# A Mamba-like block on 8 cores: xi loaded two steps ahead, the norms' inverse root on ScalarE

## The chip, the cores and the metric

The kernel runs on the 8 cores of one Trainium2 chip. Each core handles 2 of the 16 images and shares nothing with the others. The time is the device time of the slowest core, in microseconds (us). Engines are named as in the profile: PE (TensorE; PEld its weight loads), DVE (VectorE), ACT (ScalarE), POOL (GpSimd) and SP (SyncE, which here only issues DMAs).

## What is computed

x is (16, 128, 64, 64) in float32. Cut to what matters:

```
h  = silu(dwconv3x3(fc1 x))                       # 128 -> 256 channels, per image
xi, z = split(in_proj h); xi = silu(xi)
# per direction k (forward, reversed) over the 4096 positions l:
dt, B, C = split(x_proj[k] xi)                    # 16, 16, 16 rows
dt = softplus(dt_proj[k] dt + dt_b[k])
hs = hs * exp(dt * A) + dt * xi * B               # 16 states per channel
y_k = sum over states(hs * C) + D[k] * xi
y  = y_forward + y_reversed
y  = layernorm_channels(y) * silu(z)              # norm 1: (y - mean) / sqrt(var + 1e-6) * w + b
y  = layernorm_channels(out_proj y)               # norm 2
out = fc2 y + x
```

## The kernel before

Each core walks through 32 **steps**, s = 16 b + 8 k + w: image b, direction k, window w of 512 positions. A step has 16 **slots** n, one for each state, and each engine's program is written out by hand, slot by slot; semaphores tie them together. For each state DVE makes u = dtx * B for both halves of the 256 channels (`make_u`, L1327, into PSUM) and scans (L1334, h), with the decay exp(dt * A) from ACT (L1025). POOL multiplies h by C (L1446, hc), and PE transposes and adds hc into y_bank (L600). For two to four states in a step the work is **swapped**: ACT writes the decay into u_bank (L1045) and POOL makes u (L1433, into the buffer named decay), which relieves DVE. B and C come back from DRAM as rows that stand on all partitions: bc_rows, two states per DMA of 1 MB, issued by ACT's queue (L993) four slots before their use. `keep_carry` (L1039) saves the last column of h for the next window.

In step s the next step is prepared too: PE's `low_ranks(s+1)` (L634) in slot 1 multiplies xi by the small weights low_w into pre_bank; ACT copies the result (`copy_low`, L977, low_rows) and stores B and C; PE projects dt (L644), ACT does `dt_linear` (L1007, L1008) and `dt_softplus` (L1014 Exp, L1016 Ln), POOL adds and multiplies by xi (L1418, L1428, dtx). `low_ranks` waits for the xi window (semaphore s_xi_in) and, where the step before made new xi values, for `silu_xi` (L939, xi_out), which ACT runs in slot 0 between two table loads and which empties pre_bank. ACT's loads of function tables are written out: one set for Silu, one for Exp and Ln, and the latter is active everywhere but around the Silu calls.

xi and z are computed once per image, ahead of the steps and beside them (`early` and `late` units of half a window), and stored in DRAM. For steps 0 to 7 xi is made in place; from step DIRECT = 8 on, `load_window` brings it back from DRAM into xi0 or xi1 by the parity of the step.

In direction 1 the window of y is complete, and is post-processed in the two steps that follow: norm 1 (index 0; `total_y`, then statistics, `normalize`, `affine1`, POOL's `gate` with z), out_proj, norm 2 (index 1), transposes, fc2, x added, `finish_out`. `post1` and `post2` say which of the two lies in a step: norm 1 in steps 9 to 16, norm 2 in steps 10 to 17, and for image 1 from 25 on and after the last step. The variance comes either from DVE (bn_stats, bn_aggr; ACT's `moments_out`, L1110 and L1111) or from ACT (`sum_squares`, L1097 to L1104). POOL takes the inverse root (`inverse_root`, L1400, a power of -0.5; called in POOL's slots 7 and 10) and multiplies it by minus the mean (L1403, shift); ACT's `normalize` (L1118) waits for that.

SP works its DMAs off in the order of the program and stops at the first whose semaphores aren't there. In step s: `load_window(s+1)`, then z, x, the halo of the next unit, the stores of xi_out and z_out, and last the store of the result, which waits for `finish_out` in slot 12. `load_window` issues xi (L518) and then always the three small weights of the direction, low_w, dt_w and dt_b (L503 to L505).

## Time and profile before

| | |
|---|---|
| median of 3 runs | 1863.85 us (1861.37 to 1871.79) |
| profiled execution | 1861.65 us |
| its span, slowest core (core 2) | 1859.9 us |
| spans of all cores | 1849.0 to 1859.9 us |
| busy on core 2: DVE, POOL, PE, ACT | 1724.8, 1640.9, 1421.1, 1350.7 us |
| instructions on core 2 | 22886 |

The span goes from a core's first instruction to its last; the time of an execution holds what lies around it too. A trace row gives busy time of an engine and the idle time just ahead of it, with the instruction or DMA that ended that. Idle time of an engine that others don't wait for costs nothing. Such a releaser is inferred; "issue" stands where the trace shows none.

### The profile page before, as it was taken

The numbers are of one execution on the slowest core, as the hardware profiler recorded it, in microseconds if no ns is written. First come the engines' busy times: TensorE is split into PE (matmuls) and PEld (weight loads), VectorE is DVE, ScalarE is ACT, GpSimd is POOL, SyncE is SP. The second block draws the span as 40 slices with busy tenths as digits, with TensorE's granted clock in tenths as the row PEclk, the third lists the DMA queues.
The fourth block names the chain that finished last, engine by engine and source line by source line (L and its number), as shares of the span: only waits on it lengthen the run. The fifth ranks groups of instructions, "written<-read, shape, count | busy, mean of one in ns | idle before, by whom it ended". The sixth has DMA issues, their size and how long they took to land. (4 is left out here: it accounts for less than half of the span.)

```text
span 1859.9 us, 22886 instructions; the slowest of 8 cores (1849.0 to 1859.9 us)
## 1 busy us (share of the span) xinstructions
PE 1421.1 (76%) x7012; PEld 1077.6 (58%) x7012; DVE 1724.8 (93%) x1968; ACT 1350.7 (73%) x2500; POOL 1640.9 (88%) x830
## 2 busy tenths in 40 slices
PE   5899998887778877787877777866666776776665
PEld 4687776675566655565655655644444554554553
DVE  1779999999999989999999999999999999999991
ACT  2777788887677788887878767675555678777763
POOL 0388999999999999998999999999999999999982
PEclk9988889998788899998989888776656687887786
DMA  3654555566564565655656455554455445564431
GB/s 85 204 155 186 180 187 185 167 193 208 192 202 169 170 207 162 208 184 174 211 188 199 165 186 205 187 184 172 164 177 199 157 169 195 189 202 175 169 129 34
DMA packets 111646, 328.90 MB, mean 177 GB/s; under 512 B 44982, under 2 KB 62608, under 8 KB 78756
## 3 DMA queue, kind: packets, MB, share of 16 engines
q10 hardware_dynamic: 38912, 270.55, 42.2%
q1 hardware_dynamic: 72612, 56.90, 10.7%
q8 instruction: 55, 0.90, 0.2%
q14 instruction: 67, 0.55, 0.1%
HBM read 304.35 MB, written 23.07 MB: 176 GB/s over the span
## 5 line engine op out<-in xcount | busy, mean ns | idle before, releaser
L1446 POOL TENSOR_TENSOR hc<-h,bc_rows 128x1024 f32<-128x1024 f32 x512 | 1203.7, 2365 | 163.1 <-DVE h L1334 138.4
L1334 DVE TENSOR_TENSOR_SCAN h<-decay,carry,u_bank 128x512 f32<-128x512 f32 x726 | 886.4, 1263 | 3.6 <-ACT carry L1039 3.6
L600 PE MATMUL y_bank<-ident,hc 128*128 128x128 f32 x4096 | 663.5, 318 | 245.0 <-POOL hc L1446 216.3
L600 PEld LDWEIGHTS y_bank<-ident,hc 128*128 128x128 f32 x4096 | 560.4, 165 | 414.7 <-POOL hc L1446 314.6
L1025 ACT ACTIVATE decay<-dt,A 128x512 f32<-128x512 f32 x836 | 554.0, 715 | 114.7 <-DVE h L1334 88.1
L1327 DVE TENSOR_TENSOR u_bank<-dtx_bank,bc_rows 128x512 f32<-128x512 f32 x836 | 531.4, 681 | 1.7 <-ACT dtx_bank L999 1.7
L1334 DVE TENSOR_TENSOR_SCAN h<-u_bank,carry,decay 128x512 f32<-128x512 f32 x170 | 207.6, 1263 | 22.2 <-issue 15.2
L1433 POOL TENSOR_TENSOR decay<-dtx,bc_rows 128x1024 f32<-128x1024 f32 x94 | 222.6, 2368 | 2.3 <-DMA bc_rows<-bc_scratch 2.3
L1045 ACT ACTIVATE u_bank<-dt,A 128x512 f32<-128x512 f32 x188 | 128.0, 688 | 90.6 <-DVE h L1334 89.9
L610 PE MATMUL post_bank<-x_halo,conv_w 128*128 128x256 f32 x504 | 136.4, 422 | 14.4 <-ACT xi L939 11.4
L1334 DVE TENSOR_TENSOR_SCAN h<-decay,u_bank 128x512 f32<-128x512 f32 x110 | 127.7, 1202 | 11.6 <-ACT carry L1039 11.1
L610 PE MATMUL pre_bank<-x_halo,conv_w 128*128 128x256 f32 x504 | 128.3, 397 | 2.4 <-DMA x_halo<-in_x 2.4
L634 PE MATMUL pre_bank<-xi,low_w 128*48 128x512 f32 x128 | 84.1, 794 | 56.3 <-DMA dt_b<-in_dt_b 31.0
L610 PEld LDWEIGHTS post_bank<-x_halo,conv_w 128*128 128x128 f32 x504 | 102.9, 214 | 30.2 <-issue 15.7
L610 PEld LDWEIGHTS pre_bank<-x_halo,conv_w 128*128 128x128 f32 x504 | 96.1, 202 | 15.5 <-DMA x_halo<-in_x 3.5
L644 PE MATMUL pre_bank<-low_rows,dt_w 16*128 16x512 f32 x126 | 86.7, 773 | 4.0 <-ACT dt_lin L1008 4.0
L1007 ACT ACTIVATE dt_exp<-pre_bank,dt_b 128x512 f32<-128x512 f32 x63 | 43.4, 689 | 57.8 <-PE pre_bank L644 57.6
L1428 POOL TENSOR_TENSOR dtx<-dt,xi 128x512 f32<-128x512 f32 x62 | 79.4, 1281 | 0.0
L1418 POOL TENSOR_TENSOR dt<-dt_exp,dt_lin 128x512 f32<-128x512 f32 x62 | 79.3, 1278 | 0.0
L600 PE MATMUL post_bank<-ident,o 128*128 128x128 f32 x116 | 27.2, 380 | 59.5 <-ACT o L1118 57.8
L634 PEld LDWEIGHTS pre_bank<-xi,low_w 128*48 128x48 f32 x128 | 16.5, 153 | 95.0 <-issue 57.2
L697 PE MATMUL post_bank<-out_w,gated 128*128 128x256 f32 x232 | 65.1, 409 | 4.5 <-ACT o L1082 4.3
(163 smaller groups left out, 1529.5 us busy)
## 6 DMA issues: line engine op xcount, KB each, us to landing
bc_rows<-bc_scratch ACTq DMA_DIRECT2D x256, 1024.0 KB, 5.2
xi<-xi_scratch SPq DMA_DIRECT2D x24, 512.0 KB, 6.1
z_in<-z_scratch SPq DMA_DIRECT2D x16, 512.0 KB, 6.1
z_scratch<-z_out SPq DMA_DIRECT2D x29, 256.0 KB, 6.0
xi_scratch<-xi SPq DMA_DIRECT2D x16, 256.0 KB, 3.0
xi_scratch<-xi_out SPq DMA_DIRECT2D x16, 256.0 KB, 5.9
x_in<-in_x SPq DMA_DIRECT2D x16, 256.0 KB, 6.7
out<-result SPq DMA_DIRECT2D x16, 256.0 KB, 2.1
```

The costliest lines, as they stand in the source:

```text
L600: return mm(out, in_, ident[:, :], is_transpose=True, start=start, stop=True, skip_group_check=True)
L610: last = mm(out, conv_w[:, tap, a * P:(a + 1) * P], x_halo[par][:, dy:dy + ROWS, dx:dx + W], start=(tap == 0), stop=False)
L634: last = mm(pre_bank[0:LOW, :], low_w[:, c, :], xi[par][:, c, :], start=(c == 0), stop=(c == HALVES - 1))
L644: mm(pre_bank[:, :], dt_w[:, a * P:(a + 1) * P], low_rows[0:RANK, :], start=True, stop=True).then_inc(s_dtp, 1)
L1025: last = run(decay[:, n % RING, a, :], dt[s % 2][:, a, :], ACT.Exp, scale=A[:, s // WINS % DIRS, a, n:n + 1])
L1045: run(u_bank[a][:, :], dt[s % 2][:, a, :], ACT.Exp, scale=A[:, s // WINS % DIRS, a, n:n + 1]).then_inc(s_sdecay, 1)
L1327: V.tensor_tensor(u_bank[a][:, :], dtx_bank[a][:, :], bc_rows[:, n % C_RING, 0, :], ALU.mult).then_inc(done, 1)
L1334: V.tensor_tensor_scan(h[:, n % RING, a, way], rows[0], rows[1], 0.0 if st.fresh else carry[:, n, a:a + 1], ALU.mult, ALU.add).then_inc(do ...
L1418: G.tensor_tensor(dt[par][:, a, :], dt_exp[:, a, :], dt_lin[:, a, :], ALU.add).then_inc(s_dt, 1)
L1428: G.tensor_tensor(dtx[:, a, :], dt[par][:, a, :], xi[par][:, a, :], ALU.mult).then_inc(s_dtx, 1)
L1433: G.tensor_tensor(decay[:, n % RING, :, :], dtx[:, :, :], bc_rows[:, n % C_RING, 0, :].rearrange("p (a n) -> p a n", a=1).broadcast_to((P, ...
L1446: G.tensor_tensor(hc[:, n % RING, :, :], h[:, n % RING, :, :], bc_rows[:, n % C_RING, 1, :].rearrange("p (a n) -> p a n", a=1).broadcast_t ...
```

## The change

Three things:

1. `load_window` for step s+2 is called in step s, behind the stores of xi_out and z_out and ahead of the store of the result. It waits for low_ranks(s+1), the dtx of step s, the xi stored in DRAM, and in direction 1 the skip term of step s, which reads the same buffer.
2. The weights of the direction are loaded only where it changes (s+2 a multiple of 8), ahead of xi.
3. rstd is computed on ACT as exp(-0.5 * ln(var + eps)); POOL keeps only the product with minus the mean. `minus_half` is gone. The mean is negated first, then Ln and Exp follow.

```
 def xi_in_count(s):
-    return 48 if s < DIRECT else 48 + 64 * (s - DIRECT + 1)
+    return 48 * (s // WINS + 1) + 16 * max(s - DIRECT + 1, 0)
...
-            def load_window(s1, b, k, win, par, skips=0):
+            def load_window(s1, b, k, win, skips):
                 src = xi_dram[b, :, :, win * WIN:(win + 1) * WIN]
-                stored = 16 * (b * PRES + 2 * win + 2)
                 wait(sp, s_skip, skips)
-                wait(sp, s_xi_st, stored)
-                wait(sp, s_dtx, 2 * (s1 - 1))
-                wait(sp, s_low, s1 - 1)
-                wait(sp, s_lin, 2 * s1)
-                sp.dma_start(xi[par][:, :, :], src).then_inc(s_xi_in, 16)
-                load_directions_weights(k)
+                wait(sp, s_xi_st, 16 * (b * PRES + 2 * win + 2))
+                wait(sp, s_dtx, HALVES * (s1 - 1))
+                wait(sp, s_low, s1)
+                if s1 % WINS == 0:
+                    wait(sp, s_lin, HALVES * s1)
+                    load_directions_weights(k)
+                sp.dma_start(xi[s1 % 2][:, :, :], src).then_inc(s_xi_in, 16)
...
             def step(st):
                 b, k, w, s = st.b, st.k, st.w, st.s
-                skips = b * WINS + k * w
-                if not st.last and s + 1 >= DIRECT:
-                    k1, w1 = divmod((s + 1) % STEPS, WINS)
-                    load_window(s + 1, (s + 1) // STEPS, k1, w1 if k1 == 0 else WINS - 1 - w1, (s + 1) % 2, skips)
...
+                s2 = s + 2
+                if DIRECT <= s2 < IMAGES * STEPS:
+                    b2, k2, w2 = s2 // STEPS, s2 // WINS % DIRS, s2 % WINS
+                    load_window(s2, b2, k2, w2 if k2 == 0 else WINS - 1 - w2, b * WINS + k * (w + 1))
                 if st.post2:
                     store_out(st.p2, st.p2 // WINS, WINS - 1 - st.p2 % WINS)
...
+            def inverse_root(i, variance, p, scale):
+                run(var_log[i][:, :], variance, ACT.Ln, bias=eps[:, 0:1], scale=scale).then_inc(s_log[i], 1)
+                act.wait_ge(s_log[i], p + 1)
+                run(rstd[i][:, :], var_log[i][:, :], ACT.Exp, scale=-0.5).then_inc(s_rstd[i], 1)
...
-                run(var_eps[i][:, :], squares[i][:, :], ACT.Identity, bias=eps[:, 0:1], scale=1.0 / INNER).then_inc(s_ve[i], 1)
+                inverse_root(i, squares[i][:, :], p, 1.0 / INNER)
...
-                run(var_eps[i][:, :], moments[i][:, :, 1], ACT.Identity, bias=eps[:, 0:1]).then_inc(s_ve[i], 1)
                 run(negated[i][:, :], moments[i][:, :, 0], ACT.Copy, scale=-1.0).then_inc(s_neg[i], 1)
+                inverse_root(i, moments[i][:, :, 1], p, 1.0)
...
-            def inverse_root(i, p):
-                pool.wait_ge(s_ve[i], p + 1)
-                wait(pool, s_norm[i], p)
-                G.tensor_tensor(rstd[i][:, :], var_eps[i][:, :], minus_half[:, :], ALU.pow).then_inc(s_rstd[i], 1)
+            def shift_of(i, p):
                 pool.wait_ge(s_neg[i], p + 1)
                 pool.wait_ge(s_rstd[i], p + 1)
+                wait(pool, s_norm[i], p)
                 G.tensor_tensor(shift[i][:, :], negated[i][:, :], rstd[i][:, :], ALU.mult).then_inc(s_shift[i], 1)
```

How this moves SP's DMAs, in the program order around step 11 (out_0 is the result, L541 and L538; the waits in brackets are the semaphores' names). Before, from the store of step 10's result to that of step 11, with the load of xi for step 12 first:

```order
L541 DMA out_0<-result 128x512 [waits result_ready]
L518 DMA xi0<-xi_scratch 128x2x512 [waits low_ranks_ready,dtx_ready,dt_positive_part_ready,xi_stored,skip_ready]
L503 DMA low_w<-in_low_w 128x2x48
L504 DMA dt_w<-in_dt_w_t 16x256
L505 DMA dt_b<-in_dt_b 128x2
L528 DMA z_in<-z_scratch 128x2x512 [waits z_stored,gated_ready]
L535 DMA x_in<-in_x 128x512 [waits fc2_ready]
L489 DMA x_halo0<-in_x 128x2x64 [waits conv_ready]
L489 DMA x_halo0<-in_x 128x4x64
L497 DMA xi_scratch<-xi_out 256x1x256 [waits xi_ready]
L499 DMA z_scratch<-z_out 256x1x256 [waits z_ready]
L541 DMA out_0<-result 128x512 [waits result_ready]
```

The change, from step 10's result to step 11's, with the load of xi for step 13 ahead of the latter:

```order
L538 DMA out_0<-result 128x512 [waits result_ready]
L525 DMA z_in<-z_scratch 128x2x512 [waits z_stored,gated_ready]
L532 DMA x_in<-in_x 128x512 [waits fc2_ready]
L488 DMA x_halo0<-in_x 128x2x64 [waits conv_ready]
L488 DMA x_halo0<-in_x 128x4x64
L496 DMA xi_scratch<-xi_out 256x1x256 [waits xi_ready]
L498 DMA z_scratch<-z_out 256x1x256 [waits z_ready]
L516 DMA xi1<-xi_scratch 128x2x512 [waits dtx_ready,low_ranks_ready,xi_stored,skip_ready]
L538 DMA out_0<-result 128x512 [waits result_ready]
```

The load of xi no longer stands behind the store that waits for slot 12, and the three weights are gone from the step.

ACT around norm 2 of a window whose moments DVE makes, in slots 8 and 9. Before:

```order
L1045 ACTIVATE u_bank0<-dt1,A 128x512 [waits h_ready]
L1110 ACTIVATE var_eps1<-moments1,eps 128x4 [waits norm2_shift,norm2_moments]
L1111 ACTIVATE negated1<-moments1 128x4
L1039 COPY carry<-h 128x4 [waits h_ready]
L1118 ACTIVATE o<-o,shift1,rstd1 128x256 [waits norm2_shift]
```

The change:

```order
L1042 ACTIVATE u_bank0<-dt1,A 128x512 [waits h_ready]
L1114 ACTIVATE negated1<-moments1 128x4 [waits norm2_shift,norm2_moments]
L1092 ACTIVATE var_log1<-moments1,eps 128x4
L1094 ACTIVATE rstd1<-var_log1 128x4 [waits norm2_variance_log]
L1036 COPY carry<-h 128x4 [waits h_ready]
L1122 ACTIVATE o<-o,shift1,rstd1 128x256 [waits norm2_shift]
```

One instruction more stands ahead of the carry, and it waits for the one before it. On POOL the power (L1400) is gone, and the shift (L1404) waits for the mean and for rstd, both of ACT.

## Rows read from the trace of the kernel before

**Rows 1.** The page, busy time, share of the span and instructions.
```profile
PE 1421.1 (76%) x7012; PEld 1077.6 (58%) x7012; DVE 1724.8 (93%) x1968; ACT 1350.7 (73%) x2500; POOL 1640.9 (88%) x830
```
**Rows 2.** Windows, core 2: length, busy PE, PEld, DVE, ACT, POOL, clock, DMA share, GB/s.
```profile
607.30:1069.10 461.80, 366.03 (x1935) 274.61 (x1936) 435.38 (x526) 374.14 (x726) 432.35 (x231) 0.92 0.57 186
...
724.70:780.60 55.90, 43.28 (x248) 32.31 (x248) 54.83 (x68) 48.29 (x97) 53.18 (x29) 1.00 0.62 192
953.50:1013.00 59.50, 44.70 (x232) 32.52 (x232) 51.86 (x66) 48.34 (x94) 55.96 (x31) 0.91 0.57 185
1013.00:1069.10 56.10, 43.81 (x215) 32.76 (x216) 53.76 (x66) 40.94 (x72) 54.78 (x29) 0.88 0.56 190
...
1597.50:1652.00 54.50, 39.42 (x194) 28.25 (x194) 54.39 (x62) 43.45 (x101) 51.84 (x29) 0.78 0.55 188
```
**Rows 3.** Waits of PE, core 2, 600 to 1080: us in total, times, longest.
```profile
PE pre_bank L634 <- DMA dt_b<-in_dt_b: 29.4, 7, 6.8
```
**Rows 4.** Timeline, core 2, steps 11 and 12: start, us, instruction, idle before it.
```profile
660.77 1.19 SPq L505 DMA_DIRECT2D dt_b<-in_dt_b  x1
...
665.26 0.84 ACT L939 ACTIVATE xi_out<-pre_bank,in_b 128x256 f32<-128x256 f32 x2
...
670.10 3.40 PE L634 MATMUL pre_bank<-xi,low_w 128*48 128x512 f32 x4 [6.83 <-DMA dt_b<-in_dt_b]
...
673.54 0.58 ACT L977 COPY low_rows<-pre_bank 48x512 f32<-48x512 f32 x1 [3.98 <-PE pre_bank L634]
...
680.47 1.30 ACT L1045 ACTIVATE u_bank<-dt,A 128x512 f32<-128x512 f32 x2
...
681.35 2.46 DVE L1334 TENSOR_TENSOR_SCAN h<-u_bank,carry,decay 128x512 f32<-128x512 f32 x2 [3.29 <-POOL decay L1433]
...
726.10 1.89 PE L634 MATMUL pre_bank<-xi,low_w 128*48 128x512 f32 x4 [2.92 <-DMA dt_b<-in_dt_b]
```
**Rows 5.** Windows of core 2 and then core 3, columns as above.
```profile
core 2: us, PE busy (x) PEld busy (x) DVE busy (x) ACT busy (x) POOL busy (x), PEclk, DMA share, GB/s
600.00:1080.00 480.00, 377.97 (x2005) 283.15 (x2006) 453.58 (x546) 388.70 (x750) 450.55 (x240) 0.92 0.57 188
...
core 3: us, PE busy (x) PEld busy (x) DVE busy (x) ACT busy (x) POOL busy (x), PEclk, DMA share, GB/s
600.00:1080.00 480.00, 388.89 (x2046) 291.03 (x2045) 466.73 (x560) 398.25 (x764) 462.37 (x245) 0.91 0.60 192
```
**Rows 6.** Waits of PE, core 3, 600 to 1080.
```profile
PE pre_bank L634 <- DMA dt_b<-in_dt_b: 9.9, 4, 2.8
```
**Rows 7.** Landing of bc_rows (L993), then of xi (L518), core 2.
```profile
DMA to landing us min/median/max: 4.2/5.2/10.7
...
DMA to landing us min/median/max: 3.9/6.1/9.0
```
**Rows 8.** Instructions of L1400 and L1111, core 2: ns min, median, max.
```profile
L1400 POOL TENSOR_TENSOR rstd<-var_eps,minus_half x32: 1000/1014/1048, 592.1 to 1846.9; 128x4 f32<-128x4 f32 x32
...
L1111 ACT ACTIVATE negated<-moments x11: 188/189/193, 639.4 to 1846.7; 128x4 f32<-128x4 f32 x11
```
**Rows 9.** Groups by line: busy us, mean ns, idle before; then one timeline row, step 10.
```profile
L1016 ACT ACTIVATE dt_exp<-dt_exp 128x1024 f32<-128x1024 f32 x32 | 33.9, 1059 | 1.0
...
L1234 ACT ACT_TABLE_LOAD x21 | 26.9, 1283 | 0.4
...
635.04 1.34 ACT L1025 ACTIVATE decay<-dt,A 128x512 f32<-128x512 f32 x2 [0.89 <-DVE h L1334]
```
**Rows 10.** Timeline, core 2, tail: norm 1 of the last window.
```profile
1824.69 0.30 ACT L1110 ACTIVATE var_eps<-moments,eps 128x4 f32<-128x4 f32 x1 [0.84 <-DVE moments L1318]
...
1826.45 2.07 ACT L1118 ACTIVATE yt<-yt,shift,rstd 128x256 f32<-128x256 f32 x4 [1.37 <-POOL shift L1403]
```
**Rows 11.** Cores: span and clock.
```profile
core 3: 1851.0 us, clock 0.827
```
**Rows 12.** Timeline, core 2, step 16; then waits of POOL over the span.
```profile
955.28 0.84 ACT L939 ACTIVATE xi_out<-pre_bank,in_b 128x256 f32<-128x256 f32 x2
...
POOL decay L1433 <- DMA bc_rows<-bc_scratch: 2.3, 3, 1.2
```

More of the change, by code:

```diff
@@ L286, in build @@
         fc2_b = sb("fc2_b", [P, 1])
-        minus_half = sb("minus_half", [P, BLOCKS])
         eps = sb("eps", [P, 1])
@@ L323, in build @@
         shift = [sb(f"shift{i}", [P, BLOCKS]) for i in range(2)]
-        var_eps = [sb(f"var_eps{i}", [P, BLOCKS]) for i in range(2)]
+        var_log = [sb(f"var_log{i}", [P, BLOCKS]) for i in range(2)]
         negated = [sb(f"negated{i}", [P, BLOCKS]) for i in range(2)]
@@ L420, in build @@
         s_mom = [sem("norm1_moments"), sem("norm2_moments")]
-        s_ve = [sem("norm1_var_eps"), sem("norm2_var_eps")]
+        s_log = [sem("norm1_variance_log"), sem("norm2_variance_log")]
         s_rstd = [sem("norm1_rstd"), sem("norm2_rstd")]
@@ L459, in build @@
         ]
-        SETUP_DVE = 7
+        SETUP_DVE = 6
         block = ctx.enter_context(nc.Block())
@@ L1270, in _ @@
             V.memset(ones[:, :], 1.0).then_inc(s_setup_dve, 1)
-            V.memset(minus_half[:, :], -0.5).then_inc(s_setup_dve, 1)
             V.memset(eps[:, :], EPS).then_inc(s_setup_dve, 1)
@@ L1451, in step @@
                     if st.post2 and n == 7:
-                        inverse_root(1, st.p2)
+                        shift_of(1, st.p2)
                     if st.post1 and n == 10:
-                        inverse_root(0, st.p1)
+                        shift_of(0, st.p1)
                     first_dt = 10 if st.first else 8
@@ L1468, in _ @@
             gate(end - 2, 1)
-            inverse_root(0, end - 1)
-            inverse_root(1, end - 2)
+            shift_of(0, end - 1)
+            shift_of(1, end - 2)
             gate(end - 1, 0)
             gate(end - 1, 1)
-            inverse_root(1, end - 1)
+            shift_of(1, end - 1)
 def in_parts(rows):
```

## The prediction

> **What bounds the kernel now.** The page first [rows 1]: VectorE (DVE) is busy for 1724.8 of 1859.9 us, GpSimd (POOL) for 1640.9. An average over 32 steps says little, so I cut the span into steps (each begins with its first scan) and read busy time in them [rows 2]. The reader is to see two kinds. In image 1, direction 1 (row 1597.50) DVE is busy 54.39 of 54.5 us: only less DVE work would shorten such a step. Steps 10 to 17 together (row 607.30) last 461.8 us and hold 435.4 of DVE work: core 2 has 26.4 us of idle DVE there, and what the change can win between start and tail lies there.
>
> Why these steps wait: PE's list of waits [rows 3] shows low_ranks (L634), the first matmul of the next step's dt, B and C, waiting 29.4 us in 7 waits for `dt_b`, the last of the four DMAs that load_window issues. Step 11 shows one [rows 4], from 665.0 on: SyncE (SP), which had to store step 10's result first, issues dt_b at 660.77; low_ranks starts at 670.10, 5.1 us into the step, after 6.83 us of waiting. ScalarE (ACT), in order, waits 3.98 us for it before low_rows, all behind is late, the swapped decay of state 4 (u_bank, L1045) comes at 680.47, and the scan sits 3.29 us. Its row names a POOL decay as releaser; ACT's first half ended at 680.47 + 0.69 = 681.16, 0.2 before the scan, so I put it down to ACT. In step 12 low_ranks waited 2.92 us too, but began 1.4 us into its step; DVE lost 55.9 - 54.83 = 1.07 us [rows 2, 4]. So DVE's idle time follows the start of low_ranks, above a floor of about 1 us that has another cause.
>
> How low that floor is, core 3 tells [rows 5, 6]. Its low_ranks waited 9.9 us for the DMA, never over 2.8, and in 600 to 1080 its DVE was busy 466.73 of 480 us, core 2's 453.58: 13.3 idle against 26.4.
>
> **The change, part by part.**
>
> *xi two steps ahead.* By the order of instructions the load for step s+2 stands in step s, behind z, x, halo, xi_out and z_out and ahead of the result's store; it waits for low_ranks(s+1) and, in direction 1, for skip(s), both of slots 1 to 4. It lands within 9.0 us [rows 7]; low_ranks(s+2) comes some 40 us later (a step of 55.9 less four of its 16 slots). All waits of L634 for DMA should go. But PE then meets the wait that the DMA hid: low_ranks also needs silu_xi to have emptied pre_bank, and in step 11 that row ends at 665.26 + 0.84 = 666.1 [rows 4]. So low_ranks moves from 5.1 to 1.1 us, and in step 12 by 0.3 only. I take what core 3 shows as what remains: 26.4 - 13.3 = **13.1 us** less for core 2. The ends are 0, if DVE idles for other causes, and 26.4, all of it.
>
> What moves with it: 63 weight DMAs vanish (25 sets of three become 4); they cost SP's time alone, 0. Behind the new waits on SP stands only the store of the result, which waits for slot 12 anyway, some 28 us later: 0; without that cover the next z and x would come late, and through them the gate and fc2. The xi load moves among z, x, halo and two stores. It could delay bc_rows, which is issued four slots (4 x 3.5 = 14 us) before its use and lands in 5.2, at worst 10.7 us [rows 7]: 0, with 3 us of cover at worst.
>
> *The power leaves POOL.* 32 times 1014 ns [rows 8] go, and the hop between power and shift: 1.15 us each; the shift stays. POOL's time counts only where it is the bound: step 16 (55.96 busy of 59.5 us, two roots) and step 17 (54.78 of 56.1, one) [rows 2]. That is 3.4 us at most; POOL also stands idle there, so I take **1.5 us**. The ends are 0 and 9: 3.4, and at most 1 us in each of steps 10 to 15, as step 12's idle time.
>
> *ACT gets it.* Before: one Identity for eps, 0.30 us [rows 10]. After: Ln with a bias tile, Exp without one, between the 0.19 of the Copy without bias [rows 8] and 0.30, and ACT's wait for itself, 1.0 us over 32 in dt_softplus [rows 9]. That is 32 x 0.3 = 10 us more for ACT. Cover: behind the norm of slot 7 ACT waits 0.89 us for DVE [rows 9]. So 0; if the cover is gone, the 16 norms of steps 9 to 17 cost up to 4.8. POOL now waits for the end of Exp, 0.4 us later than for var_eps, and has 0.20 instead of 1.35 us to do then: the shift comes 0.7 us sooner.
>
> Tables: dt_softplus runs Exp and Ln with 1.0 us of idle time in 32 pairs, while a table load takes 1283 ns [rows 9]; by the order of instructions there are 121 loads before and after. So 0. The Trainium skill ("ScalarE: Activation LUTs", Table sets) says that the set natural_log_exp_and_others holds exp and ln, so one load serves both, and that a switch of sets costs some 2.7 us; by that price 64 switches would add an estimated 170 us to ACT. The trace agrees with the first: no load stands between the two.
>
> *Tail.* Three norms lie one behind the other on the last chain. From var_eps to normalize is 1824.69 to 1826.45, 1.76 us [rows 10]; after: negated and Ln 0.4, Exp 0.3, shift 0.20, two hops 0.15, some 1.05. Three times 0.7: **2.1 us**, ends 0 and 3.
>
> *Sum.* Core 2: 1859.9 - 13.1 - 1.5 - 2.1 = 1843.2. But the time is that of the slowest core, and core 3 took 1851.0 [rows 11] although it hardly suffered from late DMAs: it gets the 1.5 and 2.1 alone, 1847.4. The profiled execution took 1861.65, 1.75 more than its longest span: 1849.15, so **1849 us**, 12.7 below its own execution. That execution stands 2.2 below the median of the three runs, 1863.85; I keep 1849 against it (14.9 less, 0.8%), since how late a DMA lands, which should spread the runs today, is what goes.
>
> **The rivals.** A measurement can tell about 0.5% from no change: 1854.5 and 1873.2 are the bounds.
>
> A, the forecast.
>
> B, the wait is replaced. Low_ranks still waits for silu_xi, and in step 16 that ends at 955.28 + 0.84 = 956.1 [rows 12], 2.6 us into the step. The floor (carry and swapped Exp on ACT) may grow where ACT has 0.3 us more per norm. If half of the 13.1 comes back: 1849 + 6.5 = 1855.5, no change. For: ACT is at 48.3 of 55.9 us in step 12 [rows 2]. Against: core 3 has this very wait and idles 13.3.
>
> C, more. POOL made the floor: with 1.15 us less per root it closes, 9 instead of 1.5: 1849.15 - 7.5 = 1841.5. For: POOL is at 53.2 of 55.9 us in step 12. Against: ACT came last in step 11.
>
> D, slower. xi, 512 KB, follows z, x, halo and two stores within some 5 us and holds up bc_rows. It decides from 14 us of landing on, instead of 10.7; each us beyond stands on DVE in 24 loads: at 1.0 us the bound of 1873.2 is reached, at 2 us 1849 + 48 = 1897. For: bc_rows is already waited for at times, 2.3 us on POOL [rows 12]. Against: today xi meets bc_rows too, and the worst landing keeps 3 us. The Trainium skill ("DMA: Bandwidth & Descriptors", Issuing engines are not separate DMA queues) says that DMAs issued by different engines run on the same 16 DMA engines and interleave. By that rule SP's load cannot be kept apart from ACT's bc_rows wherever it stands; the spread of 4.2 to 10.7 us in rows 7 agrees.
>
> That the change doesn't load earlier is excluded by the order of instructions.
>
> **How the numbers follow.** A 0.60, B 0.27, C 0.08, D 0.05. A reaches from 1844 to a little above 1854.5 (0.04 of its 0.60): faster is 0.56 + 0.08 = 0.64. Slower is D's 0.05 and 0.01 of B, together 0.06. The rest, 0.30, is the same. The range goes from 1840, below C, to 1861, B with two late starting cores as cores 2 and 3 now: about 0.1 is left out on either side.
>
> **What would show it.** Right: no wait of L634 for a DMA in steps 11 to 17; low_ranks 0.7 to 2.7 us into each step, waiting for xi_out; DVE idle 10 to 15 us in those 480 us on every core; no rstd row on POOL, Ln and Exp rows of 0.2 to 0.3 us on ACT; 1.05 us from Ln to normalize in the tail; steps 18 to 30 as now. Wrong: 20 us of idle DVE with low_ranks early; longer gaps that ACT ends; bc_rows landing above 14 us; cores whose spans lie as far apart as now.

## The result, and the profile after

The changed kernel takes 1857.74 us (median of 15 runs, 1853.07 to 1863.92) against 1864.9 (15 runs, 1856.83 to 1877.12) for the one before: ratio 0.9958, interval 0.9939 to 0.9976. That is 0.4% less, within what the prediction called no change. It had forecast 1849 us and "faster". 1857.7 lies inside its range, and 8.7 us above its number.

The profiled execution took 1861.12 us. The slowest core is core 2, as before:

```profile
core 2: 1859.3 us, clock 0.795
...
core 5: 1842.2 us, clock 0.846
...
die 0 (median of its cores): 1853.4 us, clock 0.806
die 1 (median of its cores): 1840.2 us, clock 0.846
```

The page, busy time:

```profile
PE 1466.9 (79%) x7012; PEld 1111.1 (60%) x7012; DVE 1725.4 (93%) x1967; ACT 1356.1 (73%) x2532; POOL 1608.8 (87%) x798
```

POOL lost 32 instructions and 32.1 us, ACT got 32 and 5.4 us; DVE has the same work as in [rows 1]. Waits of the first matmul of low_ranks (now L631), core 2, 600 to 1080 us (us in total, times, longest), and the start of step 11, which now begins at 667.94:

```profile
PE pre_bank L631 <- ACT xi_out L936: 23.8, 8, 4.8
```

```profile
667.76 0.84 ACT L936 ACTIVATE xi_out<-pre_bank,in_b 128x256 f32<-128x256 f32 x2
...
668.65 3.39 PE L631 MATMUL pre_bank<-xi,low_w 128*48 128x512 f32 x4 [2.59 <-ACT xi_out L936]
...
672.08 0.58 ACT L974 COPY low_rows<-pre_bank 48x512 f32<-48x512 f32 x1
```

The 29.4 us of waiting for dt_b [rows 3] are gone. Low_ranks starts 0.7 us into the step instead of 5.1 [rows 4], and now waits for xi_out, as forecast. DVE idles 9.5 to 14.8 us in 600 to 1080, depending on the core, 26.4 on core 2 before [rows 5].

To see where the time went I cut every core's span at its first scans, as the prediction did for core 2. Mean over the eight cores, in us; the last stretch runs from the first scan of step 31 to the last DVE instruction, and some 13 us of other work follow it. "Again" is a second profiled execution of the changed kernel; the others are told below.

| | before | after | again | load only | root only | hybrid |
|---|---|---|---|---|---|---|
| start to step 9 | 602.9 | 606.0 | 605.8 | 601.7 | 602.6 | 601.7 |
| steps 10 to 17 | 458.5 | 446.0 | 444.3 | 450.7 | 448.6 | 444.8 |
| steps 18 to 23 | 313.1 | 313.5 | 313.9 | 313.3 | 313.1 | 313.6 |
| steps 24 to 30 | 379.0 | 383.9 | 383.9 | 378.8 | 382.1 | 378.8 |
| step 31 on | 85.6 | 84.3 | 84.5 | 85.3 | 84.7 | 84.0 |

Steps 10 to 17 got 12.5 us shorter. Steps 24 to 30, where the prediction saw no change, got 4.8 longer. Most of the spread in the first row is a lower granted clock on some cores in steps 0 to 2, which the last section shows; it is there in nine of the fourteen profiled executions, the one of the kernel before included (its cores 2 and 3). The cores without it average 601.1, 601.5 and 601.7 us in before, after and again, so I compare by stretch.

### The profile page after: what moved, and what is told of

It is laid out like the page before. It is cut to its first block and busy times, and to the rows that moved or that the text cites. A ratio compares the mean times of both kernels' runs of the same rounds, so it can differ in the third digit from the quotient of the medians.

```text
span 1859.3 us, 22791 instructions; the slowest of 8 cores (1835.1 to 1859.3 us)
## 1 busy us (share of the span) xinstructions
PE 1466.9 (79%) x7012; PEld 1111.1 (60%) x7012; DVE 1725.4 (93%) x1967; ACT 1356.1 (73%) x2532; POOL 1608.8 (87%) x798
## 5 line engine op out<-in xcount | busy, mean ns | idle before, releaser
L597 PE MATMUL y_bank<-ident,hc 128*128 128x128 f32 x4096 | 677.8, 322 | 248.2 <-POOL hc L1447 213.6
L597 PEld LDWEIGHTS y_bank<-ident,hc 128*128 128x128 f32 x4096 | 573.4, 167 | 422.4 <-POOL hc L1447 304.1
L1434 POOL TENSOR_TENSOR decay<-dtx,bc_rows 128x1024 f32<-128x1024 f32 x94 | 222.0, 2362 | 17.3 <-DMA bc_rows<-bc_scratch 17.3
L1042 ACT ACTIVATE u_bank<-dt,A 128x512 f32<-128x512 f32 x188 | 127.3, 687 | 78.6 <-DVE h L1337 78.3
L607 PE MATMUL post_bank<-x_halo,conv_w 128*128 128x256 f32 x504 | 141.9, 436 | 6.7 <-ACT xi L936 5.6
L607 PE MATMUL pre_bank<-x_halo,conv_w 128*128 128x256 f32 x504 | 132.5, 407 | 7.1 <-DMA x_halo<-in_x 7.1
L631 PE MATMUL pre_bank<-xi,low_w 128*48 128x512 f32 x128 | 79.9, 758 | 40.3 <-ACT xi_out L936 34.1
L641 PE MATMUL pre_bank<-low_rows,dt_w 16*128 16x512 f32 x126 | 97.6, 864 | 2.6 <-ACT dt_lin L1005 2.1
L694 PE MATMUL post_bank<-out_w,gated 128*128 128x256 f32 x232 | 74.2, 455 | 2.4 <-ACT o L1079 2.4
L996 ACT COPY dtx_bank<-dtx 128x512 f32<-128x512 f32 x64 | 37.6, 590 | 51.7 <-DVE u_bank L1330 48.9
L620 PE MATMUL pre_bank<-hidden,in_w 128*128 128x256 f32 x224 | 66.5, 451 | 0.0
```

The lines of the kernel that those rows point to most:

```text
L597: return mm(out, in_, ident[:, :], is_transpose=True, start=start, stop=True, skip_group_check=True)
L607: last = mm(out, conv_w[:, tap, a * P:(a + 1) * P], x_halo[par][:, dy:dy + ROWS, dx:dx + W], start=(tap == 0), stop=False)
L631: last = mm(pre_bank[0:LOW, :], low_w[:, c, :], xi[par][:, c, :], start=(c == 0), stop=(c == HALVES - 1))
L641: mm(pre_bank[:, :], dt_w[:, a * P:(a + 1) * P], low_rows[0:RANK, :], start=True, stop=True).then_inc(s_dtp, 1)
L1042: run(u_bank[a][:, :], dt[s % 2][:, a, :], ACT.Exp, scale=A[:, s // WINS % DIRS, a, n:n + 1]).then_inc(s_sdecay, 1)
L1434: G.tensor_tensor(decay[:, n % RING, :, :], dtx[:, :, :], bc_rows[:, n % C_RING, 0, :].rearrange("p (a n) -> p a n", a=1).broadcast_to((P, ...
```

## The experiments

Twelve kernels, four on a chip at a time, each timed against the kernel before on that chip. Ratios are to that kernel. All diffs are against the changed kernel unless something else is said.

**1. Load only.** The changed loads; the root as before, by power on POOL.

```diff
-                inverse_root(i, squares[i][:, :], p, 1.0 / INNER)
+                run(var_eps[i][:, :], squares[i][:, :], ACT.Identity, bias=eps[:, 0:1], scale=1.0 / INNER).then_inc(s_ve[i], 1)
...
+                G.tensor_tensor(rstd[i][:, :], var_eps[i][:, :], minus_half[:, :], ALU.pow).then_inc(s_rstd[i], 1)
```

> xi loaded two steps ahead, the weights once for each direction; the power stays on POOL as before. Three theories of the 3.0 to 7.5 us that steps 24 to 30 are longer in the changed kernel (378.8 before, 381.6 to 386.4 now). Theory root: Ln and Exp on ACT cost it. Then steps 24 to 30 last 378.8 to 379.5 us on every core here, steps 26 to 30 are 54.45 us, and steps 10 to 17 keep the gain, 444 to 450 us (up to 1.5 more than the change for the power on POOL). Time: 1857.7 less about 4 (mean excess of steps 24 to 30, 5.2, less the 1.5) = 1852 to 1856, ratio 0.993 to 0.996. Theory load: the moved xi load costs it. Then steps 24 to 30 last 382 to 386 us here too, and the time is 1858 to 1862. Theory clock: it was the chance of one execution; then steps 24 to 30 scatter here from core to core by over 2 us.

Measured: 1849.58 us against 1860.47, ratio 0.9948 (0.9928 to 0.9968). Steps 24 to 30 last 378.8 us, on every core within 0.2, as theory root had it.

**2. Root only.** The loads of before, the root on ACT.

> The inverse root on ScalarE as Ln and Exp, with the loads of before. Theory root: steps 24 to 30 last 382 to 386 us (54.9 to 55.1 us for each of steps 26 to 30, against 54.45), steps 10 to 17 stay at 457 to 462 us on the cores whose dt_b is late, the tail is about 2 us shorter; the time is 1864.9 + 5 - 2 - 1.5 = 1866, ratio 1.000 to 1.003. Theory load: steps 24 to 30 stay at 378.8 to 380 us and the time is 1861 to 1863, ratio 0.998 to 0.999.

Measured: 1855.56 us, ratio 0.9976 (0.9956 to 0.9996), below the 1.000 to 1.003 of theory root. Steps 24 to 30 last 381.6 to 383.3 us: the root makes them longer, the load does not by itself. But steps 10 to 17, expected at 457 to 462, came to 448.6. So the root alone is worth 9.9 us there and the load alone 7.7, and both together only 12.5: each removes part of what the other does.

What each removes is seen in DVE's idle time, by the state whose scan waits. Mean per core, in us:

| | before | load only | root only | after |
|---|---|---|---|---|
| scan of state 4, steps 10 to 17 | 9.5 | 0.7 | 5.7 | 0.8 |
| scan of state 14, steps 10 to 16 | 4.8 | 4.9 | 0.7 | 0.6 |

The other waits of DVE are left out of this table. State 4 is the late low_ranks of [rows 4]. State 14 is a second wait, which the prediction had counted as part of the first. That the root alone takes 3.8 us off state 4 too has to do with the store of the result: the load stands behind it in SP's order. In the trace of before, xi was issued 8.0 or 8.3 us ahead of the first scan in all of steps 11 to 14 on all cores, right behind the store; in root only it was issued 9.6 us ahead in 16 of these 32, those in which the store was already out.

**3. The load held back.** One wait more on SP ahead of the load, for slot 8's hc.

```diff
+                    sp.wait_ge(s_hc, STATES * s + 8)
                     b2, k2, w2 = s2 // STEPS, s2 // WINS % DIRS, s2 % WINS
```

> The changed kernel with one wait more on SyncE: the xi load is issued after slot 8's hc (some 28 us into the step) instead of at 16 to 18 us. Theory collision (the xi load lengthens the landing of the bc_rows pairs issued at 13 and 21 us, for which make_u on POOL waits 17.3 us in 9 waits on core 2): POOL's waits for bc_rows fall under 8 us on core 2, bc_rows issued at 13 us lands within 9 us, steps 10 to 17 last 441 to 446 us (2 to 3 us less), steps 24 to 30 lose up to 1 us; time 1854 to 1856, ratio 0.9945 to 0.9955. Rival (z, x, halo and the two stores alone make bc_rows late): waits of POOL for bc_rows stay at 12 us or more, the time stays at 1857 to 1859, ratio 0.996. Second rival: the load lands too late for low_ranks (over 56 us into the step) and the waits of before come back, 1860 or more.

Measured: 1847.24 us, ratio 0.9941 (0.9919 to 0.9963), an interval that holds 0.9958 too; the time is 7 us below the expected 1854 to 1856, which had been worked out on another chip's 1864.9 for the kernel before. POOL's waits for bc_rows fell from 7.9 us per core (5.8 in the second execution) to 2.7, and on core 2 from

```profile
L1434 POOL TENSOR_TENSOR decay<-dtx,bc_rows 128x1024 f32<-128x1024 f32 x94 | 222.0, 2362 | 17.3 <-DMA bc_rows<-bc_scratch 17.3
```

to 0.3. Steps 10 to 17 last 444.2 us, beside 446.0 and 444.3: whatever the held load saves is less than two executions of one kernel lie apart. That the xi load causes the longer waits for bc_rows fits this run, but is not shown. Load only has the load in the same place and waited 2.6 us per core; weights only, with the load where it was before, waited 5.9, and the kernel before 3.7. These waits scatter by several us among executions.

**4. Hybrid.** ScalarE takes the roots of image 0 and of the tail, POOL the power of image 1's other 13 norms.

```diff
+def root_by_scalar(i, p):
+    return p < WINS or p >= IMAGES * WINS - 1 - i
...
+                if not root_by_scalar(i, p):
+                    run(var_log[i][:, :], variance, ACT.Identity, bias=eps[:, 0:1], scale=scale).then_inc(s_log[i], 1)
+                    return
```

> The changed loads; ScalarE takes the root of image 0's norms (steps 9 to 17) and of the three norms of the tail, POOL the power of the other 13 norms of image 1. Theory root: steps 24 to 30 last 378.8 to 379.5 us on every core, steps 10 to 17 are as in the changed kernel (444 to 450), the tail as there; the time is 1857.7 - 5 = 1852 to 1854, ratio 0.993 to 0.994. Theory load: steps 24 to 30 stay at 382 to 386 and the time at 1857 to 1859.

Measured: 1841.71 us, ratio 0.9911 (0.9877 to 0.9946). Steps 24 to 30 are back at 378.8 on every core and steps 10 to 17 keep their gain. The interval lies below that of the kernel before and overlaps a little with the changed kernel's 0.9939 to 0.9976; runs 5 and 6 compare the two on one chip. The expected time of 1852 to 1854 came from another chip; its ratio, 0.993 to 0.994, lies inside the interval.

**5. Hybrid, load held back.** The edits of 3 and 4.

> The hybrid (changed loads, root on ScalarE for image 0 and the tail, power on POOL for the other norms of image 1) with the xi load held until slot 8's hc. If the collision of the xi load with bc_rows costs what the slot-8 kernel showed against the changed one (446.0 to 444.2 us in steps 10 to 17), steps 10 to 17 fall here from 444.8 to 443.5 us, and the time from 1841.7 to 1840 to 1841, ratio 0.9895 to 0.991. If the lateness of bc_rows had no part in it, steps 10 to 17 and the time stay as in the hybrid. If the later load comes too late for low_ranks on some core, 1843 or more.

Measured: 1847.46 us against 1863.29, ratio 0.9909 (0.9887 to 0.9931). Steps 10 to 17 last 444.6 us (444.8 in the hybrid) although POOL waited 4.0 instead of 5.7 us per core for bc_rows. The fall to 443.5 us that the collision would have given did not come, and the ratio is the hybrid's 0.9911. If rival D's mechanism is at work, it costs nothing that can be measured.

**6. The changed kernel again**, beside 5, 7 and 8.

> The changed kernel itself once more, to have it timed and profiled on the same chip as its relatives. From the parts: load alone gave 1849.6, root alone 1855.6, before 1860.5 here. Steps 24 to 30 are regular at 381.6 where no scan of state 7 waits, and 1.7 us longer for each such wait. Theory A (the load two ahead makes such waits likelier: in the first trace 6 of 8 cores had one or more, in the root-only trace 2 of 8): 5 or more cores above 382.5 us. Theory B (chance of the clock's phase): 0 to 4 cores. Time 1850 to 1858, ratio 0.994 to 0.998.

Measured: 1854.49 us, ratio 0.9955 (0.9937 to 0.9972), which lies apart from the interval of 5 on the same chip: the hybrid's rule for the roots is faster than the changed kernel. Seven of eight cores are above 382.5 us in steps 24 to 30, as theory A had it.

**7. Root twice.** Each Ln and Exp run once more, into a tile that nobody reads.

```diff
+                run(spare[i][:, 2 * p, :], variance, ACT.Ln, bias=eps[:, 0:1], scale=scale)
                 run(var_log[i][:, :], variance, ACT.Ln, bias=eps[:, 0:1], scale=scale).then_inc(s_log[i], 1)
                 act.wait_ge(s_log[i], p + 1)
+                run(spare[i][:, 2 * p + 1, :], var_log[i][:, :], ACT.Exp, scale=-0.5)
```

> The changed kernel with Ln and Exp of each norm run twice (the first result goes to a tile of its own that nobody reads): 0.5 us more of ACT for each norm, 1.0 for each step with two norms. Theory root (ACT has no slack in steps 26 to 30, two norms cost 0.57 us a step there): regular steps 26 to 30 become 56.0 us (1.0 more), steps 24 to 30 last 387 us or more, and steps 10 to 17 grow by 0 to 4 us. Time 1863 to 1870, ratio 0.999 to 1.004. Rival (the 0.57 us come from the order of Ln, Exp and shift, or from POOL's wait, and not from ACT's time): steps 26 to 30 stay at 55.0 to 55.3 us, the time under 1860.

Measured: 1860.66 us, ratio 0.998 (0.996 to 1.0), some 2 us below the forecast of theory root. The regular step of 26 to 30 goes from 55.0 to 55.5 us, not to 56.0, and steps 24 to 30 from 383.9 to 386.6. Step 27, core 2:

```profile
1554.93 2.45 DVE L1340 TENSOR_TENSOR_SCAN h<-decay,carry,u_bank 128x512 f32<-128x512 f32 x2
1555.02 0.19 ACT L1097 ACTIVATE rstd<-var_log 128x4 f32<-128x4 f32 x1
1555.12 1.32 ACT L1023 ACTIVATE decay<-dt,A 128x512 f32<-128x512 f32 x2
...
1558.52 2.46 DVE L1340 TENSOR_TENSOR_SCAN h<-u_bank,carry,decay 128x512 f32<-128x512 f32 x2 [1.14 <-issue]
```

The miss is in the size of what was added. The second Ln starts 0.2 us after the first and the second Exp 0.1 after its first, so two norms push ACT back by 0.47 us and not by 1.0 (worked out below from where its next decay starts). The scan of state 10 waits 1.14 us instead of 0.68, 0.46 more: ACT's delay reaches DVE whole. Steps 10 to 17 grew by 2.3 (447.4, against the mean of 446.0 and 444.3).

**8. Weights only.** The kernel before, without the three weight DMAs where the direction stays.

```diff
                 sp.dma_start(xi[par][:, :, :], src).then_inc(s_xi_in, 16)
-                load_directions_weights(k)
+                if s1 % WINS == 0:
+                    load_directions_weights(k)
```

> The kernel before, xi still one step ahead and behind the store of the result, power on POOL; the three weight DMAs are left out where the direction stays. Theory weights (dt_b, issued 1.7 to 4 us behind xi, is what low_ranks waits for): low_ranks starts at 1.0 to 2.5 us in steps 11 to 17, steps 10 to 17 last 450 to 452 us as with the load two ahead, time 1850 to 1853, ratio 0.995 to 0.997. Theory place (xi behind the store of the result, 8.0 us ahead of the step, is itself too late): low_ranks still starts at 4 us or later in step 11, now waiting for xi; steps 10 to 17 last 455 to 458 us, time 1857 to 1860, ratio 0.998 to 1.000.

Measured: 1859.81 us, ratio 0.9976 (0.9958 to 0.9994). Steps 10 to 17 last 454.8 us, between the two theories: state 4's scan waits 4.4 us per core, against 9.5 before and 0.7 with the load two ahead. The weights make about half of the lateness. The other half is xi's own place; core 7, 600 to 1080 us:

```profile
PE pre_bank L635 <- DMA xi<-xi_scratch: 23.7, 6, 6.4
```

**9 and 10. One norm each.** The hybrid with another rule: ScalarE takes norm 1 in both images, POOL norm 2 (9), and the mirror (10); the tail's three as in the hybrid.

```diff
-    return p < WINS or p >= IMAGES * WINS - 1 - i
+    return i == 0 or p >= IMAGES * WINS - 2
```

> The hybrid with another rule: ScalarE takes the root of norm 1 in both images (var 25 to 27 us into a step, its shift at 42 to 44 us), POOL the power of norm 2 (at 32 us), the three norms of the tail by ScalarE as in the hybrid. In steps 10 to 14 with the power on POOL the scan of state 14 waits 0.4 to 1.7 us (core 2: 0.69, 1.66, 1.67, 0.43, 0.62), without it it waits 0. Theory late power (the power at 43 us, just ahead of hc of state 12 and of the rows of ACT that end in the carry of state 14, makes that gap): the gaps at state 14 vanish here, steps 10 to 17 last 445 to 447 us. Theory sum (any 1.03 us of POOL costs it, since POOL is short of time over the whole step): gaps of 0.3 to 1 us stay, steps 10 to 17 last 447 to 449. In steps 26 to 30 ScalarE with one norm's root: theory one norm (only norm 1's or only norm 2's Ln and Exp reach the gap before state 10): 54.45 or 55.0 us; theory both count halves: 54.7 us.

> The mirror: ScalarE takes the root of norm 2 in both images, POOL the power of norm 1 (at 43 us of a step). Theory late power: the gaps before state 14 are there as in the load-only kernel, steps 10 to 17 last 449 to 451 us. Theory sum: 447 to 449. In steps 26 to 30: the complement of its mirror (one at 55.0 and the other at 54.45 by theory one norm; both near 54.7 by theory halves).

Measured: 1853.9 us, ratio 0.9936 (0.9909 to 0.9962) for 9, and 1850.98, ratio 0.9908 (0.9874 to 0.9942) for 10, before 1864.21. Steps 10 to 17 last 449.7 and 445.9 us, and theory late power is refuted: it is the other way round. With norm 2's power on POOL (at 32 us of a step) the gap before state 14 stays, mostly 0.8 us in every other step, and with norm 1's (at 42 us) alone it is gone from steps 10 to 14 but for 2 of 40 core-steps (a core-step is one step of one core). In step 16 a gap of 1.9 us or more stays with norm 1's power. In steps 26 to 30 the regular step is 54.79 and 54.70, against 54.45 and 55.02 with none and both: the two norms share the 0.57 us about equally.

So the path of the power is this, read in one step. Load only, core 2, from 32 us into step 12:

```profile
746.40 0.28 ACT L1108 ACTIVATE var_eps<-moments,eps 128x4 f32<-128x4 f32 x1
...
746.75 1.01 POOL L1398 TENSOR_TENSOR rstd<-var_eps,minus_half 128x4 f32<-128x4 f32 x1 [2.12 <-ACT var_eps L1108]
...
748.14 0.60 ACT L1116 ACTIVATE o<-o,shift,rstd 128x256 f32<-128x256 f32 x1 [1.28 <-POOL shift L1401]
...
755.96 0.59 ACT L1088 COPY o_t<-post_bank 128x512 f32<-128x512 f32 x1 [2.58 <-PE post_bank L598]
...
764.77 0.19 ACT L1037 COPY carry<-h 128x4 f32<-128x4 f32 x1
...
765.10 1.28 DVE L1332 TENSOR_TENSOR_SCAN h<-decay,carry,u_bank 128x512 f32<-128x512 f32 x1 [1.67 <-ACT carry L1037]
```

POOL was idle before the power. It was not the bound there, but ACT waited for its result (1.28 us), normalized o late, PE transposed o behind a convolution (2.58 us more for ACT), and the carry of state 14, behind all of this in ACT's order, came 1.67 us late. The same step in kernel 10, whose norm 2 has Ln and Exp on ACT:

```profile
743.80 0.28 ACT L1101 ACTIVATE var_log<-moments,eps 128x4 f32<-128x4 f32 x1
744.11 0.20 ACT L1103 ACTIVATE rstd<-var_log 128x4 f32<-128x4 f32 x1
...
744.45 0.20 POOL L1419 TENSOR_TENSOR shift<-negated,rstd 128x4 f32<-128x4 f32 x1 [2.51 <-ACT negated L1123]
744.68 0.60 ACT L1131 ACTIVATE o<-o,shift,rstd 128x256 f32<-128x256 f32 x1 [0.28 <-POOL shift L1419]
...
749.86 0.58 ACT L1093 COPY o_t<-post_bank 128x512 f32<-128x512 f32 x1
...
760.65 2.43 DVE L1347 TENSOR_TENSOR_SCAN h<-decay,carry,u_bank 128x512 f32<-128x512 f32 x2
```

From the input of the root to normalize are 0.88 us instead of 1.74, to the last copy of o_t 6.06 instead of 9.56, and the scan of state 14 waits for nothing. PE made 3.5 us of 0.9, by its order and by its clock, which stood at 0.50 (1.2 GHz) in load only while it worked off that stretch, and at 1.00 in kernel 10:

```profile
750.36:755.72 5.36, 5.36 (x22) 4.82 (x23) 5.36 (x8) 2.98 (x6) 5.36 (x5) 0.50 0.30 124
```

```profile
746.91:749.82 2.91, 2.91 (x21) 2.48 (x21) 2.91 (x4) 2.87 (x6) 2.91 (x3) 1.00 0.64 262
```

How much is the order's and how much the clock's I can't split. The waits of state 14 in load only are of two sizes, mostly 0.7 and 1.67 us, and this is one of the long ones.

**11. Power twice.** Load only, each power run once more into a spare tile.

> The load-only kernel (xi two ahead, power on POOL) with every power run twice (the first result goes to a tile of its own): 1.03 us more of POOL for each norm. Theory POOL counts through its successors (POOL's delay goes to PE's y_bank sums, from there in order to ScalarE's rows and to the carry): steps 10 to 17, 450.7 us with one power and 446.0 to 444.3 without, get 5 to 12 us longer (456 to 463), steps 18 to 30 stay within 2 us, the tail grows by 3 x 1.0 us; time 1858 to 1866, ratio 0.998 to 1.004. Rival (POOL's time counts only where it is the bound, steps 16 and 17: at most 3 x 1.03): steps 10 to 17 last at most 454 us, time 1852 to 1856.

Measured: 1879.94 us against 1864.21, ratio 1.0065 (1.0042 to 1.0087), 0.9948 with one power; 1858 to 1866 was expected. Steps 10 to 17 last 463.2 us (12.5 more than load only, above the 5 to 12 expected), the tail is 2.1 longer, and steps 24 to 30 last 386.9, 8.1 more, where I expected 2 at most: a gap of 1.4 us before state 14 appears in each of steps 26 to 30, where there was none. Image 1 hides the first microsecond of power, not a second.

**12. Hybrid with the loads of before.**

> The hybrid's roots with the loads of before (xi one step ahead behind the store of the result, weights each time): what the load is still worth once the roots stand well. From root-only against the changed kernel (448.6 against 445.2, the mean of two traces): steps 10 to 17 last 447 to 450 us, steps 24 to 30 378.8; the slowest core is another in each run, with one or two late loads of 3 to 5 us; time 1847 to 1851, ratio 0.993 to 0.995. If the load no longer matters: 1842, ratio 0.991. If it was worth its whole 7.7 us: 1850 or more.

Measured: 1858.63 us, ratio 0.9965 (0.9941 to 0.9988), beside 0.9911 for the hybrid. Steps 10 to 17 last 448.1 us as expected, 3.3 more than in the hybrid, but the time missed 1847 to 1851, since it is that of the slowest core: over its 12 runs the median core took 1844.7 us and the slowest on average 1856.6, 12 apart; the hybrid's in 6 runs are 1836.2 and 1841.8, 6 apart. The two ran on different chips, where the kernel before has 1852.4 and 1863.6, and 1849.4 and 1859.3. Set against these, the late load costs the median core 5.5 us and the slowest 10.5. In the profiled execution core 0's scan of state 4 waited 9.0 us once. About half of what a late load costs is paid in the maximum.

## Why the prediction was wrong

**The sum for steps 10 to 17 came out, with its terms wrong.** Forecast for core 2 was 461.8 - 13.1 - 1.5 = 447.2 us; it took 449.9 and 443.9 in the two executions, and the cores average 446.0 and 444.3. That the sum fits is luck. The step "xi two steps ahead" put 13.1 us on the load, from core 3 as the floor; the load alone is worth 8.0 on core 2, and 7.7 on the mean core, or 8.8 there by the wait of state 4. The step "the power leaves POOL" held that "POOL's time counts only where it is the bound" and took 1.5 us. Root only gave 9.9, and between load only and the changed kernel the root is worth 4.7. That step failed: a microsecond on POOL with idle time beside it went over ACT and PE to a carry. Rival C was right that the power on POOL made much of the floor; but it argued from POOL's busy share, and with the load moved too its 9 us are 4.7. The waits of state 14 stood in the trace of before, on core 3 as well, so my floor held what the change removes.

**The step that decided is "ACT gets it", priced at 0 with a cover read in image 0.** The text gave what it costs if the cover is gone only for "the 16 norms of steps 9 to 17" and then forecast "steps 18 to 30 as now". The 13 norms of image 1 ahead of the tail were in no term. There ACT has two norms, both with squares of its own, back to back. Step 28, core 2, before and after:

```profile
1627.13 0.30 ACT L1104 ACTIVATE var_eps<-squares,eps 128x4 f32<-128x4 f32 x1
1627.33 1.32 ACT L1025 ACTIVATE decay<-dt,A 128x512 f32<-128x512 f32 x2
1628.19 2.43 DVE L1334 TENSOR_TENSOR_SCAN h<-decay,carry,u_bank 128x512 f32<-128x512 f32 x2
...
1630.74 2.46 DVE L1334 TENSOR_TENSOR_SCAN h<-u_bank,carry,decay 128x512 f32<-128x512 f32 x2
```

```profile
1623.07 0.30 ACT L1092 ACTIVATE var_log<-squares,eps 128x4 f32<-128x4 f32 x1
1623.40 0.21 ACT L1094 ACTIVATE rstd<-var_log 128x4 f32<-128x4 f32 x1
1623.51 1.32 ACT L1022 ACTIVATE decay<-dt,A 128x512 f32<-128x512 f32 x2
1623.79 2.45 DVE L1337 TENSOR_TENSOR_SCAN h<-decay,carry,u_bank 128x512 f32<-128x512 f32 x2
...
1626.67 0.67 ACT L1042 ACTIVATE u_bank<-dt,A 128x512 f32<-128x512 f32 x1
...
1626.91 2.46 DVE L1337 TENSOR_TENSOR_SCAN h<-u_bank,carry,decay 128x512 f32<-128x512 f32 x2 [0.68 <-issue]
```

ACT's decay starts 0.86 us ahead of the scan of state 9 before (1627.33 to 1628.19) and 0.28 ahead of it after: ACT is 0.58 us later by two norms, and in run 7 another 0.47 (0.19 behind that scan, which began at 1554.93). The scan of state 10 needs the swapped decay (L1042) and waits 0.68 us, 0.11 before (too short for the row to show). So the 0.3 us that the prediction gave a norm, if the cover is gone, is the right size; 13 norms without a cover were left out. [Rows 2] shows it beforehand: DVE busy for 54.39 of 54.5 us meant that a delay on ACT's way to a scan would be a delay of the step. Over five steps that is 5 x 0.57 = 2.9 us, which root only shows as 3.1.

With these 13 norms back on POOL the ratio is 0.9911 and 0.9909 (runs 4 and 5), about the 0.8% of the forecast; with them on ACT it is 0.9955 on the chip of run 5.

**The rest of the 4.8 is a second wait, before state 7,** mostly of 1.7 to 2.2 us, in 12 of the 40 core-steps of steps 26 to 30 (10 of 40 in the second execution). Core 2, step 26, after:

```profile
core 2: us, PE busy (x) PEld busy (x) DVE busy (x) ACT busy (x) POOL busy (x), PEclk, DMA share, GB/s
1481.52:1488.30 6.78, 3.05 (x18) 2.38 (x18) 6.78 (x9) 3.74 (x14) 4.47 (x3) 1.00 0.56 205
1488.30:1502.00 13.70, 13.54 (x38) 8.99 (x39) 13.70 (x16) 9.12 (x19) 12.44 (x7) 0.50 0.53 162
```

```profile
1502.71 0.27 PE L695 MATMUL post_bank<-split_w,ones 74*128 74x256 bf16 x1
...
1503.02 0.38 ACT L1075 ACTIVATE o<-post_bank 128x256 f32<-128x256 f32 x1 [2.06 <-PE post_bank L695]
...
1503.75 2.55 ACT L1022 ACTIVATE decay<-dt,A 128x512 f32<-128x512 f32 x4
...
1506.97 2.46 DVE L1337 TENSOR_TENSOR_SCAN h<-u_bank,carry,decay 128x512 f32<-128x512 f32 x2 [1.75 <-issue]
```

PE was busy 3.05 of 6.78 us, then its granted clock fell from 1.00 to 0.50 (2.4 to 1.2 GHz), and in the 13.7 us at 0.50 it had no idle time left: the output projection came late, ACT waited 2.06 us for it, and the swapped decay with it. Which steps are hit depends on where such a stretch lies. In the two executions of the changed kernel all 19 waits of 1.7 us or more go with a stretch at 0.50 from 6.7 to 7.3 until 20.3 to 20.9 us into the step, and no step with such a stretch is without one; where it ended by 19.1 the wait was 1.0 us at most, mostly under 0.3. The Trainium skill ("TensorE: Matmul & The Clock Gate", What's actually happening) describes a gate on the PE clock that follows how busy PE has been; the fall behind a half idle stretch agrees with that.

Counts of such waits over 0.5 us in those 40 core-steps: none or one with the power of image 1 on POOL (before and power twice one; load only, weights only, both hybrids, hybrid with old loads none), one and two with one norm on ACT, two in root only, but 12, 10, 7 and 13 with both norms on ACT and xi two ahead (after, again, load held back, root twice). So they are frequent only with both parts of the change, though root only has two of them. The stretch itself depends on the root: one that starts 6.4 to 7.3 us into a step and lasts until 20.1 us or later stands in none of the 280 core-steps with the power of image 1 on POOL, in 2 of 40 of root only, in 1 and 0 with one norm on ACT, and in 9, 10, 6 and 13 with both roots on ACT and xi two ahead. Why the earlier load makes it likelier is not shown.

**Tables: 0, right.** No load stands between Ln and Exp, 21 of each kind as before. The Trainium skill ("ScalarE: Activation LUTs", Table sets) has exp and ln in one set; the trace agrees.

**The tail: forecast 2.1, measured 1.2** (85.6 to 84.3). The hop itself is as worked out. After, for [rows 10]:

```profile
1824.22 0.21 ACT L1114 ACTIVATE negated<-moments 128x4 f32<-128x4 f32 x1 [0.85 <-DVE moments L1321]
...
1825.22 2.07 ACT L1122 ACTIVATE yt<-yt,shift,rstd 128x256 f32<-128x256 f32 x4 [0.37 <-POOL shift L1404]
```

1.00 us instead of 1.76. Where the other us of three hops went is open.

**D was priced at 0 with 3 us of cover; the cover was not there.** bc_rows landed in up to 13.9 us on core 2 (10.7 before), and POOL waited 17.3 us for it, 2.3 before [rows 12]. The four slots, 14 us, were reckoned to the use by the scans; where POOL makes the product u it wants the rows sooner. Core 2, step 12, after:

```profile
737.00 0.37 ACTq L990 DMA_DIRECT2D bc_rows<-bc_scratch  x1
...
747.20 2.36 POOL L1434 TENSOR_TENSOR decay<-dtx,bc_rows 128x1024 f32<-128x1024 f32 x1 [0.63 <-DMA bc_rows<-bc_scratch]
```

POOL was ready 9.6 us after the issue. Runs 3 and 5 show that with fewer such waits steps 10 to 17 are at most 1.8 us shorter, no more than two executions lie apart.

**The slowest core.** The forecast took core 3 with 1.75 us as if the other seven could not exceed it. Over the 15 runs the median core took 1845.7 us and the slowest on average 1856.2, so 1849 is near the median core. Late DMAs were to be what spreads the cores, and to go. But the cores of the profiled execution lie 24 us apart (1835.1 to 1859.3), 11 before, which the prediction had named as a sign of being wrong. In 12 of the 15 runs the slowest core is in the pair (0 and 1, 2 and 3, and so on) with the lowest granted clock. In [rows 11] core 3 itself had the lower clock of the last section in steps 0 to 2 (175.5 us instead of 168.9 to 171.5); without it its span would be some 5 us shorter, by my estimate from these numbers. Run 6, the same kernel on another chip, has 6.7 us from the median core to the slowest, so how much of the distance is this change's can't be said.

## What to carry to other kernels

Find where the bound engine has no idle time (here DVE at 54.39 of 54.5 us) and price a move to another engine in those stages first: there 0.3 us a norm on an engine that feeds it came through whole, and where the bound engine idles the move can win. The hybrid, which moves the root only where it wins, is the best of these kernels by its median and apart from the changed kernel on one chip (runs 5 and 6). A short operation between two engines is priced by who waits for its result and what stands behind the waiter in order, not by its engine's share of busy time. And on eight cores look at the spread: taking out rare late waits gained 10.5 us in the slowest core and 5.5 in the median one (run 12).

## What the runs showed of the hardware

Some cores ran steps 0 to 2 at a lower granted clock that is neither of the two levels above. Windows of 50 us in step 1, core 2 and then core 5, after:

```profile
120.00:170.00 50.00, 48.89 (x236) 39.23 (x236) 45.79 (x51) 40.32 (x66) 41.04 (x20) 0.81 0.60 172
```

```profile
120.00:170.00 50.00, 43.67 (x240) 35.07 (x239) 50.00 (x56) 43.73 (x70) 45.52 (x23) 0.97 0.60 182
```

At 0.81 PE is busy for 48.89 of 50 us and DVE idles 4.2 of them; at 0.97 DVE is busy throughout. Steps 0 to 2 last 176.6 to 177.6 us on cores 0 to 3 and 168.9 to 171.4 on cores 4 to 7. Over all 14 profiled executions, the 30 cores at the lower clock took 175.3 to 177.7 us for these steps and the other 82 took 168.9 to 171.7. Those 6 us can fall to the slowest core, and no part of this change touches them.

Here all four cores of one die had it. Of the 13 dies that had it in the nine executions, 11 had it on two of their four cores. The kernel before, core 0 and then core 3 of the same die:

```profile
120.00:170.00 50.00, 44.20 (x238) 35.09 (x237) 50.00 (x55) 42.11 (x67) 45.56 (x23) 0.93 0.58 193
```

```profile
120.00:170.00 50.00, 48.88 (x237) 39.27 (x236) 45.79 (x51) 41.25 (x66) 41.01 (x20) 0.81 0.49 162
```

Cores 0 and 1 did not have it, cores 2 and 3 did. In the second execution of the changed kernel it was cores 2 to 5, two of each die; it never came on one core of a pair (0 and 1, 2 and 3, 4 and 5) alone. The Trainium skill ("TensorE: Matmul & The Clock Gate", Seeing it yourself) tells of a peak-current limit that takes a whole die to 13/16 of the clock. The 0.81 agrees with the 13/16; the whole die does not, and here the measurement decides: two cores of a die can have it while the other two do not.

And the power, 128 x 4 elements, takes 1014 ns on POOL [rows 8] where the product of the same shape takes 0.20 us.
